# Expert steps of 256 packed columns placed by a register, with the weight copy on ScalarE

## The edit

The slots are packed: an expert's slots begin where the previous one's end, so 8192 slots fill NQ = 64 tiles. TensorE works in NJ = 39 steps of up to 256 columns, all of one expert; a step's first column, computed by the router, is loaded into a register, and a step may read past its expert's slots, whose outputs the next expert's step overwrites. All turned inputs stand in one array `XTA`, all outputs in another, `YTA`, with columns for tokens; the second layer's result has the features in the partitions, so b2 is one value per partition, and TensorE turns the outputs back in pairs of tiles before the scatter. The copy of an expert's weights (now 1029 columns, before 1156) is on ScalarE. The scatters follow the gathers by 30 tiles instead of 7, and no slot is left out of the scatter, so its bounds check is gone. Buffers move to other arrays.

```diff
-NQ = (2 * T + E * (P - 1)) // P
+NQ = 2 * TT
+STEP = 2 * P
+NJ = (2 * T + E * (STEP - 1)) // STEP
...
-        WE = SCR[:, TT * C:TT * C + 4 * NWX].rearrange("p (s n) -> p s n", s=4)
-        GX = PR[:, 6:8, :].rearrange("p s n -> p (s n)")[:, 0:NR * NROW].rearrange("p (r n) -> p r n", r=NR)
-        XT = MV[:, 1, 0:4 * P].rearrange("p (s n) -> p s n", s=4)
-        GF = MV[:, 0, :].rearrange("p (s n) -> p s n", s=2)
+        NWE = 4
+        GX = RX[:, 0:NR * C].rearrange("p (r n) -> p r n", r=NR)
+        YS = RX[:, NR * C:2 * NR * C].rearrange("p (r n) -> p r n", r=NR)
+        WE = RX[:, 2 * NR * C:2 * NR * C + NWE * NWX].rearrange("p (s n) -> p s n", s=NWE)
+        XTA, YTA = SCR, PRF
+        GF = MV[:, 2:4, :]
...
+        NPAIR = NQ // 2
+        OLAG, WLEAD = 1, 2
+        SPILL = E - 1
+        TURN_OUT_LAG = SPILL + 2
+        AHEAD = 30
+        def turned_by(j):
+            if j < 0:
+                return 2
+            lead = 2 + min(3, j // 3) if j < 12 else max(2, 5 - (j - 8) // 4)
+            return max(turned_by(j - 1), min(NPAIR, j + 1 + lead))
+        def part(j, name):
             a, b = WX[name]
-            return WE[:, q % 4, a:b]
+            return WE[:, j % NWE, a:b]
+        def first_layer(j, c):
+            at = (c % 2) * STEP
+            return PS[:, 2 + 2 * (j % 2) + c // 2, at:at + STEP]
+        IN, OUT_T = PS[:, 0, 0:STEP], PS[:, 1, 0:STEP]
+        def second_layer(j):
+            return PS[:, 6 + j % 2, 0:STEP]
+        def column(engine, j):
+            return nc.values_load(ati[0:1, 1, j:j + 1], engines=(engine,), min_val=0, max_val=2 * T - 1,
+                                  skip_runtime_bounds_check_because="a step begins at a slot of its expert")
...
             def gather(q):
-                if q >= NR:
-                    pool.wait_ge(xt_done, q - NR + 1)
+                if q >= NR and q % 2 == 0:
+                    pool.wait_ge(xt_done, (q - NR) // 2 + 1)
                     pool.sem_inc(pool_held, 1)
                 nc.gpsimd.indirect_dma_start(GX[:, q % NR, :], None, xr, bass.IndirectOffsetOnAxis(
                     ap=dsti[:, 1, q:q + 1].bitcast(U32), axis=0)).then_inc(g_in[q % NR], 16)
             def scatter(q):
-                pool.wait_ge(ys_done, q + 1)
-                pool.sem_inc(pool_held, 1)
+                if q % 2 == 0:
+                    pool.wait_ge(ys_done, q // 2 + 1)
+                    pool.sem_inc(pool_held, 1)
                 nc.gpsimd.indirect_dma_start(yr, bass.IndirectOffsetOnAxis(ap=dsti[:, 2, q:q + 1].bitcast(U32), axis=0),
-                                             YS[:, q % NR, :], None, bounds_check=2 * T - 1,
-                                             oob_is_err=False).then_inc(y_out[q % NR], 16)
+                                             YS[:, q % NR, :], None).then_inc(y_out[q % NR], 16)
             pool.wait_ge(gather_ready, 1)
             pool.sem_inc(pool_held, 1)
-            for q in range(NQ + SLAG):
+            for q in range(NQ + AHEAD):
                 if q < NQ:
                     gather(q)
-                if q == SLAG:
+                if q == AHEAD:
                     pool.wait_ge(scatter_ready, 1)
                     pool.sem_inc(pool_held, 1)
-                if q >= SLAG:
-                    scatter(q - SLAG)
+                if q >= AHEAD:
+                    scatter(q - AHEAD)
...
-            def turned(q):
-                act.wait_ge(xt_done, q + 1)
-                nc.scalar.activation(XT[:, q % 4, :], PS[:, q % 2, 0:P], ACT.Copy).then_inc(xtc_done, 1)
-            def gelu(q):
-                act.wait_ge(h_done, q + 1)
+            def turned(k):
+                act.wait_ge(xt_done, k + 1)
+                nc.scalar.activation(XTA[:, k * STEP:(k + 1) * STEP], IN, ACT.Copy).then_inc(xtc_done, 1)
+            def gelu(j):
+                act.wait_ge(h_done, j + 1)
                 for c in range(HC):
-                    last = nc.scalar.activation(GF[:, q % 2, c * P:(c + 1) * P], PS[:, 2 + q % 2, c * P:(c + 1) * P],
-                                                ACT.Gelu, bias=part(q, "b1")[:, c:c + 1])
+                    last = nc.scalar.activation(GF[:, j % 2, c * STEP:(c + 1) * STEP], first_layer(j, c),
+                                                ACT.Gelu, bias=part(j, "b1")[:, c:c + 1])
                 last.then_inc(gelu_done, 1)
-            for q in range(TLEAD):
-                turned(q)
-            for q in range(NQ):
-                gelu(q)
-                if q + TLEAD < NQ:
-                    turned(q + TLEAD)
+            def take_expert(j):
+                if j >= NWE:
+                    act.wait_ge(yt_done, j - NWE + 1)
+                e = nc.values_load(ati[0:1, 0, j:j + 1], engines=(mybir.EngineType.Activation,), min_val=0, max_val=E - 1,
+                                   skip_runtime_bounds_check_because="a minimum with E - 1 bounds it")
+                nc.scalar.activation(WE[:, j % NWE, :], WALL[:, bass.ds(e, 1), :].rearrange("p e n -> p (e n)"),
+                                     ACT.Copy).then_inc(we_ready, 1)
+            for w in range(2):
+                act.wait_ge(w_in[w], 16)
+            act.wait_ge(steps_done, 2)
+            for b in range(B):
+                act.wait_ge(rows_out[b], 16)
+            for j in range(WLEAD):
+                take_expert(j)
+            for k in range(turned_by(-1)):
+                turned(k)
+            for j in range(NJ):
+                act.wait_ge(we_ready, j + 1)
+                gelu(j)
+                if j + WLEAD < NJ:
+                    take_expert(j + WLEAD)
+                for k in range(turned_by(j - 1), turned_by(j)):
+                    turned(k)
...
-            ntl, tend, off = (e8[:, k, :] for k in range(3))
-            chain(nc.vector.scalar_tensor_tensor(e8i[:, 0, :], ends, float(P - 1), begin, ALU.add, ALU.subtract))
-            chain(nc.vector.tensor_scalar(e8i[:, 1, :], e8i[:, 0, :], 7, None, ALU.arith_shift_right))
-            chain(nc.vector.tensor_copy(ntl, e8i[:, 1, :]))
-            chain(nc.vector.tensor_tensor_scan(tend, ntl, ntl, 0.0, ALU.add, ALU.max))
-            chain(nc.vector.tensor_tensor(off, tend, ntl, ALU.subtract))
-            chain(nc.vector.scalar_tensor_tensor(off, off, float(P), begin, ALU.mult, ALU.subtract))
             chain(nc.vector.tensor_tensor(sl, before[:, :-1], bank(0, E * TT), ALU.add))
-            chain(nc.vector.tensor_tensor(by_e(sl), by_e(sl), off.unsqueeze(2).to_broadcast([P, E, TT]), ALU.add))
...
+            size, nst, tend, short = (e8[:, k, :] for k in range(4))
+            chain(nc.vector.tensor_tensor(size, ends, begin, ALU.subtract))
+            chain(nc.vector.tensor_scalar(e8i[:, 0, :], size, float(STEP - 1), None, ALU.add))
+            chain(nc.vector.tensor_scalar(e8i[:, 1, :], e8i[:, 0, :], 8, None, ALU.arith_shift_right))
+            chain(nc.vector.tensor_copy(nst, e8i[:, 1, :]))
+            chain(nc.vector.tensor_tensor_scan(tend, nst, nst, 0.0, ALU.add, ALU.max))
+            chain(nc.vector.scalar_tensor_tensor(short, nst, -float(STEP), size, ALU.mult, ALU.add))
+            step = at[:, 0, :]
+            chain(nc.vector.tensor_scalar(step, prm_("count"), tend[:, E - 1:E], -1.0, ALU.min, ALU.add))
+            past, gone = (ge[:, v, :].rearrange("p (q e) -> p q e", e=E) for v in range(2))
+            chain(nc.vector.tensor_tensor(past, step.unsqueeze(2).to_broadcast([P, NJ, E]),
+                                          tend.unsqueeze(1).to_broadcast([P, NJ, E]), ALU.is_ge))
+            chain(nc.vector.tensor_tensor(gone, past, short.unsqueeze(1).to_broadcast([P, NJ, E]), ALU.mult))
+            chain(nc.vector.tensor_reduce(at[:, 1, :], past, AX_X, ALU.add))
+            chain(nc.vector.tensor_reduce(at[:, 2, :], gone, AX_X, ALU.add))
+            nc.vector.tensor_scalar(ati[:, 0, :], at[:, 1, :], float(E - 1), None, ALU.min).then_inc(steps_done, 1)
+            nc.vector.scalar_tensor_tensor(ati[:, 1, :], step, float(STEP), at[:, 2, :], ALU.mult, ALU.add).then_inc(steps_done, 1)
             dve.wait_ge(dest_done, 1)
-            chain(nc.vector.tensor_copy(dst[:, 0, :], PS[:, 4, NQ:2 * NQ]))
-            chain(nc.vector.scalar_tensor_tensor(dst[:, 1, :], bank(4, NQ), float(P), dst[:, 0, :], ALU.mult, ALU.add))
-            chain(nc.vector.tensor_scalar(dsti[:, 0, :], dst[:, 1, :], -1.0, 0.0, ALU.add, ALU.max))
+            chain(nc.vector.tensor_copy(dst[:, :], PS[:, 4, NQ:2 * NQ]))
+            chain(nc.vector.scalar_tensor_tensor(dsti[:, 0, :], bank(4, NQ), float(P), dst[:, :], ALU.mult, ALU.add))
             nc.vector.tensor_scalar(dsti[:, 1, :], dsti[:, 0, :], T - 1, None, ALU.bitwise_and).then_inc(gather_ready, 1)
-            two = float(2 * TT)
-            chain(nc.vector.scalar_tensor_tensor(dst[:, 1, :], dst[:, 0, :], two, bank(4, NQ), ALU.mult, ALU.add))
-            chain(nc.vector.tensor_scalar(dst[:, 0, :], dst[:, 0, :], 1.0, 4.0 * T, ALU.is_lt, ALU.mult))
```

(164 more changed lines are left out.)

## What the kernel has to compute

```python
x = x + conv_block(ln_c(x))             # 1x1 conv, four dynamic dilated branches, two 1x1 convs, group norms
t = to_tokens(x)                        # (4, 1024, 128)
gate_logits = ln_t(t) @ gate_w.T        # 8 experts
topk_vals, topk_idx = top_k(gate_logits, 2)
topk_w = softmax(topk_vals)
for e in range(8):
    h = gelu(ln_t(t) @ w1[e].T + b1[e])      # 128 -> 512
    y = h @ w2[e].T + b2[e]                  # 512 -> 128
    out = out + comb[:, e:e+1] * y
x = from_tokens(t + out)
```

## The kernel as it stood

| what | value |
|---|---|
| time, median of 3 runs | 423.98 us (423.03 to 425.12) |
| profiled execution, own time | 425.9 us |
| its span in the profile | 424.0 us |
| TensorE busy in the span | 311.6 us |
| GpSimd busy | 231.8 us |
| VectorE busy | 216.6 us |
| ScalarE busy | 159.9 us |
| granted TensorE clock, mean | 0.857 of full |

### Profiler output for the unedited kernel

One profiled execution on the slowest core, in us unless ns is written; L12 is line 12 of the kernel. 1 busy time (PEld: TensorE's weight loads), 2 busy tenths in 40 slices (PEclk: granted clock), 3 DMA queues, 4 the chain that ended last, 5 costly groups with the idle time before them and its releaser, 6 DMA issues.

```text
span 424.0 us, 5581 instructions
## 1 busy us (share of the span) xinstructions
PE 311.6 (73%) x1879; PEld 224.9 (53%) x1879; DVE 216.6 (51%) x458; ACT 159.9 (38%) x497; POOL 231.8 (55%) x214
## 2 busy tenths in 40 slices
PE   4978999879797409978595766878588686687343
PEld 0334443424245405468595765778587586587322
DVE  3732999999468897223243322434143243234057
ACT  4423112110125874025353534454254335344272
POOL 9100677979104340176677676767767676767300
PEclk9989898889998655598999989989889599969755
DMA  8900000000000140011111111111111111111195
GB/s 329 414 2 0 2 0 0 2 0 0 1 2 0 50 144 6 1 55 33 49 37 49 40 40 45 44 38 44 43 36 50 37 50 39 46 35 37 45 359 199
DMA packets 13212, 25.47 MB, mean 60 GB/s; under 512 B 2813, under 2 KB 6910, under 8 KB 12928
## 3 DMA queue, kind: packets, MB, share of 16 engines
q0 software_dynamic: 4544, 8.86, 7.6%
q1 hardware_dynamic: 6976, 10.30, 6.7%
q10 hardware_dynamic: 1664, 5.96, 3.6%
HBM read 16.72 MB, written 8.85 MB: 60 GB/s over the span
## 4 chain that ended last, share of the span: by engine, by line
PE 45%; DVE 15%; ACT 13%; another core or an unknown queue 8%; issue 8%; POOL 5%; DMA 4%; DVEq 0%; POOLq 0%; SPq 0%
PE PS L1101 13%; PE PS L1108 13%; ACT MV L561 7%; DVE PR L696 4%; PE PS L1086 4%; PE PS L996 4%; PE PS L948 3%; ACT SCR L527 3%; PE PS L982 2%; POOL RX L362 2%; DMA SCR<-expert_rows 2%; PE PS L1043 2%; POOL expert_rows L422 1%; DVE PR L901 1%
## 5 line engine op out<-in xcount | busy, mean ns | idle before, releaser
L561 ACT ACTIVATE MV<-PS,SCR 128x128 f32<-128x128 f32 x284 | 81.3, 371 | 118.6 <-PE PS L1101 63.6
L1108 PE MATMUL PS<-SCR,MV 128*128 128x128 f32 x568 | 86.1, 299 | 49.8 <-ACT MV L561 34.0
L1108 PEld LDWEIGHTS PS<-SCR,MV 128*128 128x128 f32 x568 | 76.1, 208 | 57.3 <-ACT MV L561 39.2
L422 POOL DMA_INDIRECT expert_rows<-PR,dsti x71 | 79.9, 1126 | 42.3 <-issue 19.2
L416 POOL DMA_INDIRECT PR<-token_rows,dsti x71 | 75.8, 1068 | 41.6 <-issue 40.9
L1101 PE MATMUL PS<-MV,SCR 128*128 128x128 f32 x568 | 82.6, 293 | 0.0
L1101 PEld LDWEIGHTS PS<-MV,SCR 128*128 128x128 f32 x568 | 76.9, 210 | 0.0
L868 DVE TENSOR_TENSOR PR<-PS,SCR 128x128 f32<-128x128 f32 x71 | 20.6, 290 | 109.3 <-remote 62.8
L369 POOL TENSOR_TENSOR PR<-PR 128x1024 f32<-128x1024 f32 x21 | 49.5, 2362 | 44.1 <-DVE PR L696 42.2
L876 DVE COPY SCR<-WALL 128x1156 f32 x71 | 55.8, 789 | 34.1 <-DVE PR L868 24.6
L696 DVE TENSOR_TENSOR PR<-RX,PS 128x512 f32<-128x512 f32 x66 | 41.6, 676 | 3.9 <-PE PS L982 3.8
(11 more groups left out here) (168 smaller groups left out, 321.6 us busy)
## 6 DMA issues: line engine op xcount, KB each, us to landing
WALL<-experts SPq DMA_DIRECT2D x1, 2312.0 KB, 19.8
WALL<-experts ACTq DMA_DIRECT2D x1, 2312.0 KB, 19.9
token_rows<-SCR SPq DMA_DIRECT2D x4, 512.0 KB, 3.2
SCR<-expert_rows SPq DMA_DIRECT2D x4, 512.0 KB, 8.8
SCR<-expert_rows ACTq DMA_DIRECT2D x4, 512.0 KB, 9.6
out<-PR SPq DMA_DIRECT2D x8, 256.0 KB, 2.2
PR<-token_rows,dsti POOLq DMA_INDIRECT x71
expert_rows<-PR,dsti POOLq DMA_INDIRECT x71
```

The lines of the kernel that those rows point to most:

```text
L422: nc.gpsimd.indirect_dma_start(yr, bass.IndirectOffsetOnAxis(ap=dsti[:, 2, q:q + 1].bitcast(U32), axis=0), YS[:, q % NR, :], None, bounds_ ...
L561: last = nc.scalar.activation(GF[:, q % 2, c * P:(c + 1) * P], PS[:, 2 + q % 2, c * P:(c + 1) * P], ACT.Gelu, bias=part(q, "b1")[:, c:c + 1])
L1108: last = nc.tensor.matmul(PS[:, 4 + q % 4, 0:C], GF[:, q % 2, c * P:(c + 1) * P], part(q, "w2")[:, c * C:(c + 1) * C], start=(c == 0), sto ...
```

## On the chip

The edit saved 3.1% of the run time.

The changed kernel takes 411.76 us (median of 10 runs, 409.82 to 415.31), the kernel before beside it 425.29 us (median of 10). The ratio is 0.9688 with a 95% interval of 0.9652 to 0.9724: the change is worth 3.1%, 13 us, where 26 were forecast.

The account below looks back on a forecast made before the run. The prediction took TensorE and GpSimd to share the old loop's limit, with waits between, and priced the new loop by TensorE at 192 us: 424 - 215 + 192 - 1.5 + 2 = 401.5 us, lowered to 398 us for overlap, range 380 to 416.

Parts of the forecast that it names:

- TensorE as what paces the loop: Expert loop: 163 us of matrix records plus 25 us of transposes on TensorE, 188 us, taken as 192 us.
- The discount for overlap: Whole sum: records overlap better in long bursts than counted, so 398 us is likeliest instead of 401.5 us.
- The router: Preparation before the loop: a few small VectorE operations fewer, about 1.5 us saved.
- The count of GpSimd's work: Expert loop: GpSimd handles 64 tiles instead of 71, at 2.8 us each 179 us, and may start earlier and finish later.
- The tail stays: End of the kernel, after the expert loop: its time was to remain unchanged, with no term in the sum.
- Start of the loop: Before the first step: four gathered tiles are needed instead of two, about 2 us more.
- The weights copy on ScalarE: Each step: copy of perhaps 1.1 us; ScalarE under 4 us a step with its other work, below TensorE's 4.9.
- The strongest way to a slower end: Each step's column load into TensorE's registers: if 1 us unhidden, the loop takes 231 us and the kernel 440 us.

## Review

### Why the prediction was right in direction and twice too large

**The main cause.** The kernel went from 425.3 to 411.8 us because its loop is held by GpSimd's indirect DMAs, before and after, and packing the slots removes 14 of 142. With 64 tiles instead of 71 in the old kernel the time fell by 5.4%, 22.8 us; with 14 idle indirect DMAs added, the changed kernel lost some 18 us (12 in the traces) and was no faster than the old one; with the gathers as plain loads by SyncE the old kernel took 347.1 us and the changed one 365.7. The rest of the change, steps of 256 columns at register-placed positions, gave back 2.4% (9.7 us). The traces show where. From the first gather to the landing of the last scatter the old kernel takes 221 us, with 64 tiles 198, the changed one 210. Of the 12 us given back, 3.6 lie between the loop's first and last matmul (190.2 us with 64 tiles, 193.8 in the changed kernel), the rest at its two ends: four gathered tiles instead of two before the first step (+2.9 us), and six scatters instead of one after the last matmul (+5.4 us before the tail).

**Step that failed: TensorE as what paces the loop.** The forecast worked out 163 us of matrix records and 25 us of transposes, called GpSimd's 179 us a side load that may start before and finish after, and took 192 us. The measured loop, 193.8 us, is near it by luck. (The sum has a slip too: its 0.154 and 0.114 us make a record of 0.268 us, and 624 of them 167 us, not 163.) A record of 256 columns takes 0.216 us from one to the next (1.73 us for eight), not 0.26. With the gathers taken off GpSimd the same 39 steps and their transposes took 152.8 us, 3.68 us a step and 3.9 where an input pair is turned as well; the kernel took 365.7 us, 43 us less. So some 41 us of the 193.8 are stalls on GpSimd's indirect DMAs, which the sum did not have. The trace of the kernel before showed it already: its slots took 3.03 us, while eight unhindered records of 128 columns took 1.06 us there (at 182.91 us, 0.112 us from one to the next), two such groups and a transpose 1.9 us as its run with plain loads has it, and waits for "remote" stood there too. Busy time divided by the number of records (0.154 us) hid that TensorE had a third of the loop free.

**The terms of the miss.** From span to span (424.0 and 412.0 us) the kernel gained 12 us and not 26. The loop gained 19.7 us, forecast 23: 3.3 us. Its end cost 5.4 us that the sum did not have. The discount for overlap, 3.5 us, did not come. The router gave 0.2 us and not 1.5, the start cost 2.9 and not 2; the tail was 0.5 us shorter.

**The count of GpSimd's work, right.** 71 tiles becoming 64, and that this matters, was in the forecast; its weight was not. The 14 DMAs less are worth 14 x 1.27 = 18 us at the distance from one issue to the next.

**End of the loop: missing.** The outputs wait for up to seven later steps that may overwrite them, so the last pairs are turned out only when all steps are done. "The tail stays" held for the 24 us after the last landing (23.8 measured), and not for the 5.4 us before it.

**Start of the loop.** +2 us was forecast for four gathered tiles instead of two, +2.9 measured. The 1.5 us expected from fewer small VectorE operations in the router did not come: the first gather is issued 0.2 us earlier. VectorE stood idle for 9.2 us before the operations that lead to it (7.0 us in the kernel after), waiting for TensorE's matmuls of the router, so operations saved ahead of that wait bring nothing; behind it there are three instead of four. And 0.2 us says little: in runs with the very same preparation the first gather came between 173.8 and 178.3 us.

**The discount.** 3.5 us were taken off because "the records overlap better in long bursts". The records are in fact shorter than counted (0.216 us), but the loop took 193.8 us all the same: by the main cause above, what TensorE saves goes into waiting for GpSimd.

**The weights copy on ScalarE.** Forecast as harmless to ScalarE; measured so: with the copy put back on VectorE the time is the same (408.07 us, where the changed kernel would take 408.5).

**The strongest way to a slower end,** a register load of 1 us exposed in every step, did not happen: steps unhindered by gathers follow each other at 3.68 us, of which 3.46 are the sixteen records.

### What to carry to other kernels

Before pricing a loop by an engine's busy time, compare the time from one step to the next with what the step takes where nothing hinders it (the last steps, when the loads are over, show it); the difference belongs to someone else. Where every tile costs a gather and a scatter on GpSimd and these hold the loop, as here, fewer tiles is what pays (3.3 us each); wider matmuls spared nothing. A deeper pipeline is paid at both ends: count the issues between the last matmul and the last landing.

### What the runs showed of the hardware that was not expected

While GpSimd issues indirect DMAs one behind the other (0.97 us each, 0.30 us apart) for 10 us or longer, signals of matmuls can reach the other engines up to 11 us after the matmuls' ends, and then mostly several within 0.5 us, about 2 us after GpSimd stops. The ends of matmuls are modelled in the profile, so the traces do not tell whether the signals are late or the matmuls themselves finish late. ScalarE's and VectorE's signals are not: every one that the trace of the changed kernel records between 240 and 340 us stands within 0.02 us of the end of its instruction (in the stretch from 251.9 to 272.1 us, a copy of the weights ended at 261.56 us and its signal is at 261.57). Pauses of 2.1 us after every eighth issue thin the delays out (five late gelus instead of 13), plain loads by SyncE of as many bytes end them (none), at nearly the same DMA share. What in the chip couples the two stays open; whether pauses shorter than 2.1 us would do, and so gain time, was not tried.
